# Second attention: scores and maxima of the next sequence in two halves between the transposes of the present one

### Which function is being tuned?

```python
qh = layernorm(x).reshape(B, S, 16, 16).transpose(0, 2, 1, 3)   # B = 8, S = 128
kh = vh = ctx.reshape(B, S, 16, 16).transpose(0, 2, 1, 3)
scores = einsum('bhqd,bhkd->bhqk', qh, kh) / sqrt(16)
scores = where(causal, scores, -10000.0)
attn = softmax(scores)
x = x + tanh(g_xattn[1]) * einsum('bhqk,bhkd->bhqd', attn, vh)
```

### What does the change do?

TensorE's turn is cut into two halves: the transposes of groups 0 and 1, then the masks of groups 0 and 1 and their scores for the next sequence, then the transposes back of the sequence before, then the same for groups 2 and 3. VectorE's turn follows it: the copy of group 1, the maxima of groups 0 and 1, the normalisation of the sequence before (it stood at the end of the turn before), the copy of group 3, the maxima of groups 2 and 3. The statistics steps move from turns 4 and 5 to turns 5 and 6, still behind each maximum. ScalarE's program is unchanged.

```diff
--- before.py
+++ after.py
@@ -854,21 +854,23 @@
             for b in range(B):
                 if b + 2 < B:
                     normed(b + 2)
-                transposed_out(b, 1)
-                transposed_out(b, 3)
+                for i in range(NQ):
+                    if i % 2 == 0:
+                        transposed_out(b, i + 1)
+                    if b + 1 < B:
+                        maximum(b + 1, i)
+                    if i == 1 and b > 0:
+                        add_heads(b - 1)
+                    if b in (5, 6):
+                        if (b, i) == (5, 0):
+                            dve.wait_ge(c_stats, HB)
+                        m = 2 * (NQ * (b - 5) + i)
+                        statistics(0, HB, m, min(m + 2, STEPS))
                 if b == B - 1:
                     norm_rows(0, HB)
                     clear_counts()
                     low(1, 2, 0)
-                for i in range(NQ):
-                    if b + 1 < B:
-                        maximum(b + 1, i)
-                    if b in (4, 5):
-                        if (b, i) == (4, 0):
-                            dve.wait_ge(c_stats, HB)
-                        m = 2 * (NQ * (b - 4) + i)
-                        statistics(0, HB, m, min(m + 2, STEPS))
-                add_heads(b)
+            add_heads(B - 1)
             dve.wait_ge(c_stats, B)
             statistics(HB, B, 0, 5)
             hidden(1, 0, 0)
@@ -1082,10 +1084,10 @@
                     pe.wait_ge(x_new, 4 + i + 1)
                 pe.matmul(bank[i], ident_bf[:], cmask[:].rearrange("p h s -> p (h s)"), start=True, stop=False)
 
-            def scores(b):
+            def scores(b, half):
                 pe.wait_ge(q_out, b + 1)
                 for t in range(KT):
-                    for i in range(NQ):
+                    for i in (2 * half, 2 * half + 1):
                         rows = slice(2 * i * C_HD, 2 * (i + 1) * C_HD)
                         mm = pe.matmul(bank[i][:, 2 * t * S:2 * (t + 1) * S], qc[b % 2][rows, t, :],
                                        KBD[rows, b, t].rearrange("p h s -> p (h s)"), start=False, stop=t == KT - 1)
@@ -1130,17 +1132,19 @@
                 queries(b)
             for i in range(NQ):
                 mask(0, i)
-            scores(0)
+            for half in range(2):
+                scores(0, half)
             for b in range(B):
-                for i in range(NQ):
-                    probabilities(b, i)
-                    if i == 1 and b > 0:
+                for half in range(2):
+                    for i in (2 * half, 2 * half + 1):
+                        probabilities(b, i)
+                    if b + 1 < B:
+                        for i in (2 * half, 2 * half + 1):
+                            mask(b + 1, i)
+                        scores(b + 1, half)
+                    if half == 0 and b > 0:
                         heads(b - 1)
-                    if b + 1 < B:
-                        mask(b + 1, i)
-                if b + 1 < B:
-                    scores(b + 1)
-                else:
+                if b + 1 == B:
                     transpose_norm(2, 0, XBANK[1][0])
                 values(b)
                 if b + 2 < B:
```

### What does the profiler show before the change?

The page is one execution under the profiler, slowest core; times in us unless marked ns, Lnnn a source line. Parts: engine busy times, 40 slices in busy tenths (PEclk is TensorE's granted clock), DMA queues, the critical chain, the costliest instruction groups (busy, mean ns, idle before and its releaser), DMA issues.

```text
span 698.3 us, 9388 instructions
## 1 busy us (share of the span) xinstructions
PE 641.7 (92%) x3018; PEld 483.0 (69%) x3018; DVE 435.6 (62%) x867; ACT 264.4 (38%) x557; POOL 51.0 (7%) x42
## 2 busy tenths in 40 slices
PE   5999899999867676984999999999999999999997
PEld 2544787888544444763788888888888888888885
DVE  7798755555776666582566556666655566556664
ACT  0200444333366565531333333334333333343332
POOL 3576020000000020010000000000000000000000
PEclk9999999999879988998999999999999999999999
DMA  7210204332000010005554444444444554444431
GB/s 245 63 47 24 83 23 139 105 110 82 12 0 3 1 46 1 0 24 149 133 130 111 109 109 107 105 105 111 110 110 108 118 111 110 110 110 106 105 83 61
DMA packets 23862, 59.72 MB, mean 86 GB/s; under 512 B 2713, under 2 KB 8889, under 8 KB 23713
## 3 DMA queue, kind: packets, MB, share of 16 engines
q1 hardware_dynamic: 21777, 56.44, 32.5%
q10 hardware_dynamic: 2064, 3.01, 1.3%
HBM read 56.90 MB, written 2.55 MB: 85 GB/s over the span
## 4 chain that ended last, share of the span: by engine, by line
PE 72%; DVE 14%; DMA 5%; issue 4%; ACT 4%; DVEq 1%; SPq 0%; ACTq 0%
PE psum L949 44%; PE psum L969 21%; DMA comb_rows<-arena 3%; DVE arena L585 3%; PE psum L1103 2%; ACT arena L476 2%; PE psum L1090 2%; DMA w_raw<-in_w_dram 1%; DVE arena L819 1%; PE psum L889 1%; DVE bnst L564 1%; DVE X L609 1%; DVE arena L827 1%; DMA X<-in_x_dram 1%; PE psum L1123 1%
## 5 line engine op out<-in xcount | busy, mean ns | idle before, releaser
L949 PE MATMUL psum<-xT_hi,w_hi 128*128 128x512 f32 x472 | 188.5, 399 | 14.1 <-DVE arena L724 9.0
L949 PE MATMUL psum<-xT_hi,w_lo 128*128 128x512 f32 x472 | 188.7, 400 | 0.0
L949 PE MATMUL psum<-xT_lo,w_hi 128*128 128x512 f32 x472 | 187.6, 397 | 0.0
L722 DVE TENSOR_TENSOR arena<-arena 128x512 f32<-128x512 f32 x104 | 72.0, 692 | 167.5 <-ACT arena L394 156.0
L394 ACT ACTIVATE arena<-psum 128x512 f32<-128x512 f32 x118 | 70.4, 598 | 228.4 <-PE psum L949 228.3
L949 PEld LDWEIGHTS psum<-xT_hi,w_hi 128*128 128x128 f32 x472 | 89.6, 190 | 37.8 <-issue 13.2
L949 PEld LDWEIGHTS psum<-xT_lo,w_hi 128*128 128x128 f32 x472 | 89.4, 189 | 21.6
L949 PEld LDWEIGHTS psum<-xT_hi,w_lo 128*128 128x128 f32 x472 | 89.3, 189 | 21.4
L399 ACT CAST h_hi<-arena 128x512 fp32r<-128x512 f32 x118 | 72.9, 618 | 75.7 <-DVE arena L724 63.1
L969 PE MATMUL psum<-h_hi,w_hi 128*128 128x512 f32 x236 | 93.0, 394 | 0.0
L969 PE MATMUL psum<-h_lo,w_hi 128*128 128x512 f32 x236 | 93.0, 394 | 0.0
(11 more groups left out here) (120 smaller groups left out, 529.0 us busy)
## 6 DMA issues: line engine op xcount, KB each, us to landing
arena<-comb_rows SPq DMA_DIRECT2D x52, 512.0 KB, 3.6
w_raw<-in_w_dram SPq DMA_DIRECT2D x57, 384.0 KB, 5.1
arena<-lag_rows_dram SPq DMA_DIRECT2D x16, 128.0 KB, 2.9
comb_rows<-arena SPq DMA_DIRECT2D x1, 1320.0 KB, 14.1
V<-in_ctx_v_dram ACTq DMA_DIRECT2D x1, 1088.0 KB, 7.5
X<-in_x_dram ACTq DMA_DIRECT2D x2, 512.0 KB, 4.4
arena<-in_ctx_T_rev_dram SPq DMA_DIRECT2D x2, 512.0 KB, 4.5
KBD<-in_ctx_T_dram SPq DMA_DIRECT2D x16, 64.0 KB, 2.7
```

The source lines that it names most:

```text
L722: dve.tensor_tensor(hh[:, cols], sg[:, cols], cb[slot][:, cols], ALU.mult).then_inc(q["sc_done"], 1)
L949: mm = pe.matmul(bank[2 * h + g], wp[:, w], xp[:, c, x], start=m == 0, stop=m == 3 * KT - 1)
```

### How long did it take before?

| what | us |
|---|---|
| time, median of 3 runs (lowest to highest) | 698.56 (698.28 to 700.56) |
| profiled execution, its time / its span | 700.15 / 698.3 |
| scores of sequence 2, 3, 4, 5, 6, 7 begin at | 210.02, 219.48, 228.95, 238.72, 249.13, 259.88 |
| how long those 16 score matmuls take, in the same order | 1.15, 1.15, 1.15, 2.09, 1.15, 2.06 |
| granted TensorE clock, 204.5 to 232.3 / 232.3 to 241.3 / 250.8 to 260.9 (share of full) | 1.00 / 0.82 / 0.71 |
| engines' busy time in the stretch 214.3 to 223.5 (9.2 us): TensorE / VectorE / ScalarE | 6.19 / 6.11 / 5.69 |
| span of the whole profile: TensorE / VectorE / ScalarE busy | 641.7 / 435.6 / 264.4 |

### Did it help?

Run time stayed within half a per cent, down by 0.35%.

The change takes the kernel from 699.4 us (now the median of 20 runs, 696.86 to 702.39) to 696.9 us (20 runs, 694.54 to 700.97): ratio 0.9965, 95% interval 0.9949 to 0.9982, about 2.5 us. The forecast of 695.0 us started from 698.56 us, the median of 3 runs. The profiled execution took 697.84 us.

A forecast was written before the change was run, and what follows sets the result against it. No engine was taken as full; a ring of waits set the second attention's 9.47 us turn. Four turns' 1.3 to 2.7 us, the last turn's about 1.0 and perhaps about 1 from the clock made about 3.5: 695.0 us, range 692.3 to 698.0.

The forecast's parts named there:

- The new ring of waits: Second attention, one sequence's exponentials to the next's: 8.8 to 9.1 us a turn, 0.3 to 0.7 less than before.
- Half the scores cost nearly all of them: TensorE's score matmuls: half of the 16, which take 1.15 us, should cost 0.75 to 1.11 us, not 0.58.
- That counts in about four turns: Second attention: the shorter turn counts in about four turns, saving 1.3 to 2.7 us.
- some 2.3 on a turn at the lower clock: Slower case: a lower-clock turn loses some 2.3 us instead of 1.2; four give about 702 us; chance of slower 0.09.
- The statistics steps: Turns 5 and 6: VectorE's steps, now on the turn's chain of waits, about 0.9 us each, eat the gain there.
- The tail: Last turn, before the experts' stage: it loses the copy's wait, so its last copy starts about 1.0 us earlier.
- A slow turn may regain about 1 us if the clock holds: A turn with lower-clock scores (2.09 us) may regain about 1 us if TensorE, pausing less, keeps its clock.

### Why the prediction held in time, and where its sum did not

A turn is counted here from the second exponentials of a sequence (those of group 1) to those of the next; turn 0 is the first. The stage runs from the first scores to the experts' first matmul, and its tail from the last sequence's second exponentials to there.

The main cause of the gain is that the normalisation no longer stands ahead of VectorE's copy of group 1. With that move alone, scores left whole, the kernel took 690.3 us against 699.6. The split of the scores, as the change has it, works against it: alone it took 714.1 us, and with split, move and the statistics steps one turn later together 2.5 us are left of the move's 9.2. These 2.5 us are a small remainder: by the two profiles the ring and the tail give 2.8 us, turns 0 and 5 lose 5.3, and some 5.5 come back where TensorE ran at the lower clock before and not after (turns 4 and 6, the tail, the experts' first ten matmuls); the part ahead of the stage was 1.0 longer. That the time fell inside the range is in part luck.

- **The new ring of waits, over TensorE's half scores and VectorE's maxima, normalisation and copy of group 3, forecast at 8.8 to 9.1 us a turn.** Right: 9.02 in turns 1 to 4, against 9.47 in an undisturbed turn before. Its terms measured: exponentials to transposes 1.20, transposes and masks 1.02, half the scores 1.16 to the first maximum (0.75 to 1.11 had been forecast), two maxima 1.60, normalisation 1.61, copy and hand-over 0.82, values to copy out 1.13, copy out 0.48. The half scores came out above their range, and the other terms were 0.17 us below the forecast in sum, which hid it. That the normalisation is one of its links was shown by putting it behind the copy of group 3: the turn fell to 7.85 us and the kernel to 690.2.
- **Half the scores cost nearly all of them.** Right in kind, but above the range: 8 matmuls take 1.13 us where 16 took 1.15, and at the lower clock 2.08 where 16 took 2.09. Single ones last 0.41 us in both kernels, so about 5.7 (16 times 0.41 over 1.15) were under way at once with 16 and 2.9 (8 times 0.41 over 1.13) with 8. Each group's matmuls sit on 32 rows of the array, and a half uses two of the four such strips. In the trace the 16 start in four sets of four, 0.2 to 0.3 us apart, and the 8 in four sets of two, just as far apart. The Trainium skill, "TensorEngine Tiling (Array Packing)", under Key Properties, says that different tiles can load and multiply in parallel; the counts here agree, though no run moved the halves to other strips.
- **"That counts in about four turns", 1.3 to 2.7 us.** The four turns gave 1.8 us by the ring, as forecast. The step that failed is that turn 0 was taken as unchanged: it ran at the lower clock, where each half of the scores takes 2.08 us, and grew from 9.18 to 12.32 us, 3.1 us that no term held. No normalisation stands in turn 0; TensorE's two halves and the values behind them closed the ring there, 3.3 us above the steady 9.02, where the prediction had put some 2.3 on a turn at the lower clock. The four profiles with halves in turn 0 show 10.99 to 12.32, the three with whole scores 8.51 to 9.33. The clock granted from 200 to 205 us was 0.50 to 0.69 in those four and 0.86 to 1.00 in those three; whether the halves keep the clock down, or only suffer from it, is not shown.
- **The statistics steps, about 0.9 us in each of two turns.** Mis-sized: turn 5 took 12.18 us against an undisturbed 9.02, 3.16 more, and turn 6 9.55, 0.53 more. In turn 5 GpSimd's weight split stretched one step from 0.16 to 1.18 us and the addition to X from 0.42 to 0.88, on the ring, and the values then ran at the lower clock, 1.91 us instead of 1.07. With the steps put behind the copy of group 3 turn 5 took 9.96 us; the kernel stayed at 697.0.
- **The tail, about 1.0 us.** Right in its mechanism: the last copy starts 4.44 us after the last sequence's second exponentials, 5.47 before. From those exponentials to the experts' first matmul it was 9.37 instead of 11.85 us; the other 1.5 us came with the clock, which before was at the lower level there (values 1.91 us, after 1.07).
- **A slow turn may regain about 1 us if the clock holds.** Turn 4 went from 10.73 to 9.02 us, 1.26 more than the ring gives; turn 6 from 11.03 to 9.55. But turn 0 and turn 5 lost to the same lower level. That fewer pauses of TensorE keep its clock up is not shown. In the two profiles the mean over the span was 0.971 and 0.972; over the runs the median was 0.974 in the 20 of the change and 0.967 and 0.968 in two sets of 13 of the kernel before, taken at other times, so what raised it stays open. It bears on the time: the change's own 20 runs reach from 694.5 us at 0.976 to 701.0 at 0.964.
- **The sum.** 695.0 us was forecast and 696.9 measured, inside the range. The stage's parts, in us: +3.14 (turn 0), -1.34 (turns 1 to 3), -1.71 (turn 4), +2.13 (turn 5), -1.48 (turn 6), -2.48 (tail), together -1.74; the rest behind the stage was 1.6 shorter and the part ahead of it 1.0 longer. Two wrong terms, turn 0 and turn 5, were partly paid by the clock in turns 4 and 6, the tail and the experts' first matmuls, which took 1.3 us less.

What stays open is when the clock falls in a given execution. There is one profile for each kernel, and where the lower level falls differs between them; variants that differ by 2 us in the stage by their profiles (the change with a whole first turn, 84.9; with the steps later, 82.6; the change itself, 84.4) took 696.9 to 697.0 us in the runs, all three.

### What carries over to other kernels?

When a change breaks one wait in a loop over several engines, write down the next ring link by link, and look for work in it that nobody in the ring needs: here 1.61 us of normalisation stood first ahead of one copy and then ahead of the other, and the small move alone (8.43 us a turn) beat the reordering around it (9.02). With the normalisation behind the second copy too the reordered turn was the shortest (7.85), but the kernel was no faster (690.2 against 690.3), as the first turn took 11.01 us instead of 9.33. Test the two halves of such a change apart; one of them can be a loss that the other hides. A batch of small matmuls that runs side by side does not get half as long when half of those side by side are taken away: 1.13 us here, where the whole took 1.15.

### What did the hardware show that was not expected?

Beside GpSimd's tensor operations (four of them over 4.06 us), VectorE's operations with two inputs in SBUF waited: the addition to X took 0.88 and in another kernel 1.36 us instead of 0.42, a step on 128 x 8 numbers 1.18 instead of 0.16. The copies out of PSUM at that time took their usual 0.68 us. The Trainium skill, "SBUF — State Buffer", under "Who interferes with whom", states that such a VectorE instruction contends with a GpSimd one that reads SBUF, and under "Summary: rules for kernel authors" that the second to issue fully blocks until the first finishes; the durations here agree. Operations that read one tensor of SBUF waited as well: one on 128 x 4 numbers took 0.55 us instead of 0.17 in the profile before, and, with the split alone, one on 128 x 256 numbers 1.43 instead of 0.41.

TensorE's clock stayed at 0.50 through 200 to 205 us of the change although TensorE was busy for all 5.00 us of it, and before it was granted 0.95 in that stretch at 3.94 us busy. So it was in all seven profiles: the four whose turn 0 has halves of the scores were granted 0.50 to 0.69 in that stretch at 5.00 us busy, the three with whole scores 0.86 to 1.00 at 3.92 to 4.21. A matmul takes longer at the lower level (0.63 us against 0.40 for the experts' first ones), so part of the busy time is the clock's own doing.
